# An attention kernel on eight cores: the upper half of the row of maxima is copied by VectorE instead of ScalarE

**Trace summary.** The page is one execution under the profiler, slowest core; times in us unless marked ns, Lnnn a source line. Parts: engine busy times, 40 slices in busy tenths (PEclk is TensorE's granted clock), DMA queues, the critical chain, the costliest instruction groups (busy, mean ns, idle before and its releaser), DMA issues.

```text
span 905.5 us, 15618 instructions; the slowest of 8 cores (904.5 to 905.5 us)
## 1 busy us (share of the span) xinstructions
PE 843.5 (93%) x6132; PEld 390.3 (43%) x6132; DVE 644.0 (71%) x1183; ACT 533.8 (59%) x888; POOL 527.9 (58%) x321
## 2 busy tenths in 40 slices
PE   5899899899999999999989999998999999999997
PEld 2444466343333333334644435654333433343464
DVE  8788456887888788645677865578787878785433
ACT  6477633276676667675646774324676667667633
POOL 7422333399888988863311233334989888988400
PEclk9799999799999999999999999996999999999999
DMA  4000000000000000000100000000000000000001
GB/s 111 1 0 1 12 13 0 1 2 1 2 1 2 13 2 1 2 1 12 24 13 12 1 1 1 0 1 1 2 2 1 1 1 2 1 1 2 1 12 35
DMA packets 3529, 6.65 MB, mean 7 GB/s; under 512 B 1280, under 2 KB 1536, under 8 KB 3456
## 3 DMA queue, kind: packets, MB, share of 16 engines
q1 hardware_dynamic: 3232, 5.61, 2.6%
q10 hardware_dynamic: 224, 0.04, 0.0%
HBM read 3.56 MB, written 2.10 MB: 6 GB/s over the span
## 4 chain that ended last, share of the span: by engine, by line
PE 79%; DVE 12%; ACT 5%; issue 3%; POOL 1%; DMA 0%; ACTq 0%; DVEq 0%
PE acc L648 31%; PE work L648 29%; PE ring L648 18%; DVE mx L1443 4%; DVE mx L1499 2%; ACT probs L1219 2%; DVE y_pad L1561 1%; DVE c_pad L1565 1%; PE acc L975 1%; DVE y_pad L1552 1%; DVE keys L1704 1%; ACT coarse L1133 1%; DMA wi<-in_w_in 0%; ACT probs L1198 0%; ACT y_pad L1133 0%
## 5 line engine op out<-in xcount | busy, mean ns | idle before, releaser
L1219 ACT ACTIVATE probs<-work 128x512 f32<-128x512 f32 x512 | 281.1, 598 | 110.8 <-PE work L648 106.6
L648 PE MATMUL acc<-probs,pt_ct 64*64 64x512 f32 x2048 | 288.4, 602 | 6.4 <-ACT probs L1219 5.9
L1443 DVE TENSOR_REDUCE mx<-ring 128x1 f32<-128x512 f32 x320 | 211.5, 681 | 74.2 <-PE ring L648 73.6
L597 POOL TENSOR_TENSOR duos<-probs 128x1024 f32<-128x1024 f32 x90 | 211.8, 2354 | 68.4 <-ACT probs L1219 53.2
L648 PE MATMUL work<-x_in,keys 64*64 64x512 bf16 x1024 | 171.5, 387 | 12.3 <-ACT probs L1219 11.7
L1443 DVE TENSOR_REDUCE mx<-work 128x1 f32<-128x512 f32 x192 | 130.3, 678 | 25.3 <-PE work L648 25.3
L648 PE MATMUL ring<-keys,x_in 64*64 64x512 bf16 (+1 forms) x576 | 113.4, 401 | 10.0 <-DVE mx L1443 8.2
L648 PEld LDWEIGHTS work<-x_in,keys 64*64 64x64 bf16 x1024 | 58.6, 107 | 109.5 <-issue 53.7
L648 PEld LDWEIGHTS acc<-probs,pt_ct 64*64 64x64 f32 x2048 | 84.4, 133 | 43.9 <-ACT probs L1219 29.8
L648 PE MATMUL work<-y_pad,w 128*128 128x512 f32 x288 | 87.2, 434 | 2.2 <-DVE y_pad L1552 2.2
L1499 DVE TENSOR_REDUCE mx<-ring 128x1 f32<-128x512 f32 x116 | 76.1, 687 | 17.3 <-PE ring L648 16.5
(11 more groups left out here) (169 smaller groups left out, 1108.0 us busy)
## 6 DMA issues: line engine op xcount, KB each, us to landing
x_in<-in_x SPq DMA_DIRECT2D x8, 256.0 KB, 4.2
out<-quads SPq DMA_DIRECT2D x16, 128.0 KB, 2.3
pc<-in_w_c SPq DMA_DIRECT2D x1, 576.0 KB, 4.8
pc<-in_w_c2p SPq DMA_DIRECT2D x1, 288.0 KB, 5.2
pc<-in_w_c2c SPq DMA_DIRECT2D x1, 288.0 KB, 5.8
idn<-in_ident SPq DMA_DIRECT2D x1, 64.0 KB, 5.6
wi<-in_w_in ACTq DMA_DIRECT2D x1, 32.0 KB, 4.2
proj_v<-in_w_v SPq DMA_DIRECT2D x2, 16.0 KB, 3.8
```

Source lines behind the costliest of these rows:

```text
L597: nc.gpsimd.tensor_tensor(duos[:, :, :], *halves, ALU.add).then_inc(duo_ready, 1)
L648: return nc.tensor.matmul(o, a, r, start=start, stop=stop)
L1219: nc.scalar.activation(probs[:, t % 8, :], score_bank(c, t), ACT.Exp).then_inc(exp_done, 1)
L1443: v.tensor_reduce(mx[:, par, lt, kc:kc + 1], bank, AX.X, ALU.max).then_inc(max_done, 1)
```

**Starting point.**

| | before |
|---|---|
| median of 3 runs | 937.43 us (908.27 to 994.89) |
| the profiled execution's time | 907.38 us |
| its span, slowest of 8 cores | 905.5 us (904.5 to 905.5) |
| granted TensorE clock, mean of the span | 0.969 (0.972 on one core) |
| PE busy | 843.5 us (93%) |
| DVE busy | 644.0 us (71%) |
| ACT busy | 533.8 us (59%) |
| POOL busy | 527.9 us (58%) |
| chain that ended last | PE 79%, DVE 12%, ACT 5%, issue 3%, POOL 1% |

**Task.**

```python
def _L1_conv_ref(x, ...):
    def pam(x, wq, bq, wk, bk, wv, bv, gamma):
        N, Cc, H, W = x.shape
        L = H * W
        xf = x.reshape(N, Cc, L)
        q = jnp.einsum('oc,ncl->nlo', wq, xf) + bq
        k = jnp.einsum('oc,ncl->nol', wk, xf) + bk[:, None]
        energy = jnp.einsum('nlo,nom->nlm', q, k)
        attn = jax.nn.softmax(energy, axis=-1)
        v = jnp.einsum('oc,ncl->nol', wv, xf) + bv[:, None]
        out = jnp.einsum('ncm,nlm->ncl', v, attn).reshape(N, Cc, H, W)
        return gamma * out + x
    p = bn_relu(conv3x3(x, w_pam1), ...)
    p = pam(p, wq, bq, wk, bk, wv, bv, gamma_pa)
    p = bn_relu(conv3x3(p, w_pam2), ...)
    c = bn_relu(conv3x3(x, w_cam1), ...)
    c = cam(c, gamma_ca)
    c = bn_relu(conv3x3(c, w_cam2), ...)
    return jnp.einsum('oc,nchw->nohw', w_out, p + c) + b_out[None, :, None, None]
```

**Modification.** VectorE copies rows 64 to 65 in the steps that prepare chunks 1 to 7 of an image, at a new token `g`; ScalarE copies rows 0 to 1 there, and both halves for chunk 0. TensorE waits for a further semaphore, `upper_row_in`, before it writes into the bank of the row again and before the first score tile of a chunk. VectorE's order in a step also has one unit between the two splits, where it had both splits in a row (`z u y u` for `z y u u`).

```diff
@@ -125,7 +125,7 @@
 PE_STEP1 = ("P1 x x p x x x w x w x x w x S x w A x x w x T x w x x w x x w x x w x m x w x x w x x w x x w x x w "
              "r x x w")
 ACT_STEP1 = "e k e e e e e e e e e e e e e e e e e e e e y e e e e e e e e e r e e"
-DVE_STEP1 = "u u k u u u u u u u u n0 u c u u n1 u n2 u n3 u u u u u u u u u z y u u u f u u u u u"
+DVE_STEP1 = "u u k u u u u u u u u n0 u c u u n1 u n2 u n3 u u u u u u u u u z u y u u f u u u u g u"
 
 
 PE_LAST1 = ("P1 x x p x x x w x w x x w x S x w A x x w x T x w x x w x x w x x w x m x w x x w x x w x x w x x w "
@@ -311,6 +311,7 @@
         mx_ready = sem("mx_ready")
         row_ready = sem("row_ready")
         row_in = sem("row_in")
+        upper_row_in = sem("upper_row_in")
         scores_ready = sem("scores_ready")
         exp_done = sem("exp_done")
         probs_used = sem("probs_used")
@@ -678,6 +679,9 @@
                 elif kind == "row":
 
                     pe.wait_ge(row_in, step_no(b, 1, c) + 1)
+                    if c:
+
+                        pe.wait_ge(upper_row_in, b * (NCH - 1) + c)
                 elif kind is not None:
 
                     pe.wait_ge(max_done, tile_no(b, 1, c, kind + 1 + 2))
@@ -1182,9 +1189,9 @@
 
                 act.wait_ge(row_ready, step_no(b, layer, c) + 1)
                 if layer:
-                    for h in (0, C):
-                        last = nc.scalar.copy(q1[h:h + 2, chunk(c)], row_bank(c)[h:h + 2, :])
-                    last.then_inc(row_in, 1)
+                    if c == 0:
+                        nc.scalar.copy(q1[C:C + 2, chunk(c)], row_bank(c)[C:C + 2, :])
+                    nc.scalar.copy(q1[0:2, chunk(c)], row_bank(c)[0:2, :]).then_inc(row_in, 1)
                 else:
                     nc.scalar.copy(qs[32:34, c % 3, :], ring[MX_COL:MX_COL + 2, bank, :]).then_inc(row_in, 1)
 
@@ -1645,6 +1652,10 @@
                         split_mix(b, c, (0,) if kind == "y" else (1,))
                     elif kind == "y":
                         split_mix(b, c)
+                    elif kind == "g" and nxt:
+
+                        dve.wait_ge(row_ready, step_no(b, 1, c + 1) + 1)
+                        v.tensor_copy(q1[C:C + 2, chunk(c + 1)], row_bank(c + 1)[C:C + 2, :]).then_inc(upper_row_in, 1)
                     elif kind == "f" and nxt:
                         finish_max(b, 1, c + 1, 1 - par)
```

**Forecast.** TensorE was taken to bound the second layer's attention, at 93% of the span. From 908 us, minus 3 (middle), plus 5.6 (step's end), minus 1.4 (ScalarE) gave about 909 us, range 899 to 917 us.

**Effect.** New time over old: 1.0057, so slower.

| | before | after |
|---|---|---|
| median of 6 runs each | 908.65 us | 914.31 us |
| ratio, with its 95% interval | | 1.0057 (1.003 to 1.0084) |
| the profiled execution's time | 907.38 us | 914.07 us |
| its spans by core | 904.5 to 905.5 us | 909.8 to 912.2 us |
| granted TensorE clock | 0.969 | 0.970 |

The change makes the kernel 0.57% slower, little but clear of the noise. A few executions of either kernel run at a lower clock, and the ratio leaves them out. The mean clock is nearly the same in the two profiles (0.969 and 0.970), so it explains nothing. The forecast was 909 us, with no change worth the name; 914.31 us lies within its range of 899 to 917 us.

What follows compares the result with a forecast made beforehand.

Steps and rivals of the forecast that it cites:

- Where the change acts, and how the loss would come about: Second layer's attention, step's end: VectorE's copy delays the last reduction, so its ring bank, probability products and numerator copy come later.
- The size of that loss: Step's end: VectorE's copy, costed at about 0.6 us, loses 0.4 us a step, 5.6 us over 14.
- The middle of the step: At the `y_pad` split, one reduction later: TensorE's 0.54 us wait can shrink, gaining 0.2 us a step, 3 us over 14.
- ScalarE's relief: Step's end: ScalarE's exponentials come 0.58 us earlier and save TensorE perhaps 0.1 us a step, 1.4 us in all.
- The strongest way to the other side, 892 us: Reductions do not bind at the step's end; TensorE gains 0.54 us mid-step and 0.58 us at the end, 15.7 us.

**Why the prediction was wrong: VectorE's copy cost a full step 0.76 us, not 0.4.**

The main cause of the measured 0.57% is VectorE's time at the end of a step. Two kinds of step have to be told apart. Each core makes the moved copy 14 times, once a step. In 12 of them, the full steps, reductions of the maxima stand behind it on VectorE; in the 2 that prepare an image's last chunk, the short steps, none does. With a copy of the same size on VectorE that nobody reads and that no score tile waits for, full steps took 30.87 us, as with the real one; without it, and all else the same in these steps, they took 30.11 us. The 0.76 us, 12 times, are 9.1 us; smaller gains take back 3.6 us. (Before, a full step took 30.29 us and the whole kernel 908.65 us; after, 30.87 us and 914.31 us.)

- **Where the change acts, and how the loss would come about: right.** The prediction said that VectorE's copy delays the reduction behind it, that this reduction frees a ring bank late, and that the probability products and ScalarE's numerator copy follow. The trace after shows just this: the reduction starts at 267.06 us, the unit that needs its bank at 267.80 us with 0.53 us of waiting, the numerator copy at 269.15 us. It is not the first score tile's wait for the copy: with the copy that nobody reads, the first two score tiles went ahead of its end, the unit behind them waited 0.98 us for the same reduction, and the step was as long.
- **The size of that loss: wrong, and this is the step that failed.** The copy was costed at about 0.6 us, like VectorE's other 512-column reads, and 0.4 us in each of 14 steps was to be lost, 5.6 us. It took 0.83 us, and the loss was 0.76 us in each of 12 steps, 9.1 us. The copy lasts 0.69 us and did not overlap its neighbours. Two reductions of 0.68 us start 0.60 us apart; the copy starts 0.71 us after the reduction in front, and the next reduction 0.72 us after the copy. The Trainium skill, "VectorE: DVE Perf Modes", section "Two Vector instructions with no wait between them", gives as a model that an instruction is held until every earlier one has finished if it reads from another start quadrant (a quadrant is a group of 32 partitions) than the last instruction that read that memory, or writes to another than the last that wrote there. The trace agrees: the copy works on partitions 64 and 65, the reductions from partition 0, and the copy starts 0.03 us behind the end of the reduction in front, the next reduction 0.03 us behind the end of the copy. The unread copy, on partitions 96 and 97, kept the same distances within 0.01 us. No run put the copy on partitions from 0, so that the partitions are the reason is read, not tried.
- **The middle of the step: too high.** 0.2 us a step, 3 us in all, were forecast from the new order of the splits. With that order alone a full step was 0.07 us shorter and the kernel took 907.72 us (ratio 0.9994, 0.9984 to 1.0004). TensorE's wait of 0.54 us for a reduction had become one of 0.55 us for the `y_pad` split.
- **ScalarE's relief: too low in sum.** 0.1 us a step, 1.4 us in all, were forecast for 14 equal steps. A full step gained 0.11 us, which is the forecast size, but by another way than the one given: all of it came with the upper copy put first while ScalarE still made both, and the removal of the upper copy gave nothing more (30.11 us with it and without it). The 2 short steps gained 0.73 us each, 0.59 us by the removal (29.11 us with it, 28.52 us without) and 0.14 us with the order of the two (29.25 to 29.11 us, the latter with the unread copy on VectorE, behind which nothing stands there). Together this is 2.8 us. The prediction did not set the short steps apart.
- **The sum by measured terms.** A full step: -0.07 (order of the splits) - 0.11 (ScalarE) + 0.76 (VectorE's copy) = +0.58 us. A short step: -0.14 - 0.59 = -0.73 us. 12 x 0.58 - 2 x 0.73 = 5.5 us; measured are 5.7 us. The prediction's sum was +1.2 us from 908 us. Of the 4.3 us between 1.2 and 5.5, VectorE's copy makes 3.5 and the middle 2.2, and ScalarE takes back 1.4.
- **The strongest way to the other side, 892 us,** needed the whole of TensorE's wait in the middle to go, and the reductions not to bind at the step's end. In the middle 0.07 us went, and at the end the reductions do bind in 12 of 14 steps. In the 2 where none stands there, ScalarE's relief came in full: with VectorE's copy in these two alone, and the new orders of the splits and of ScalarE's two copies, the kernel took 904.90 us (ratio 0.9963, 0.9949 to 0.9977).

What was not tried: the halves exchanged, VectorE copying rows 0 to 1 and ScalarE rows 64 to 65. If the copy then overlapped its neighbours as reductions do, it would take about 0.6 us of VectorE's time instead of 0.83; that is an estimate from the starts above.

**What to carry to other kernels.**

An engine with 71% of busy time over the span can still set the pace in one stretch: look whether its instructions stand back to back there, and who fills the buffers that they free. Cost a moved instruction by the distances from start to start that its like has in the trace, not by those of its neighbours: here a like stood in the trace before, the `c_pad` split, which works on partitions 64 to 127. It starts 0.71 us after the reduction in front and what follows 0.71 us after it, where reductions follow each other after 0.60 us:

```profile
256.87 0.68 DVE L1443 TENSOR_REDUCE mx<-work 128x1 f32<-128x512 f32 x1
257.58 0.69 DVE L1565 TENSOR_TENSOR c_pad<-ring,c_pad 64x512 fp32r<-64x512 f32 x1
258.29 0.75 DVE L1561 SCALAR_TENSOR_TENSOR y_pad<-ring,bv_g,y_pad 64x512 fp32r<-64x512 f32 x1
```

And count the steps by kind: where a loop's last pass lacks the work that makes an engine busy, a move that loses in the others can win in that one.

**What the runs showed of the hardware.**

- On VectorE a 2x512 copy from a bank on partitions 64 and 65 between two reductions on 128 partitions costs 0.83 us, by which the starts of the two reductions move apart (from 0.60 to 1.43 us). That is 0.14 us more than its duration of 0.69 us. A 128x512 reduction between its like costs 0.60 us at a duration of 0.68 us. The kind of instruction alone does not decide it: of two `TENSOR_TENSOR` instructions of 0.69 us, one on all partitions (269.77 us in the kernel after) lets the next reduction start after 0.60 us, and one on partitions 64 to 127 (259.61 us) after 0.71 us.

```profile
269.77 0.69 DVE L1497 TENSOR_TENSOR wnum<-acc,upper_lower 128x512 f32<-128x512 f32 x1 [0.82 <-ACT upper_lower L1158]
270.37 0.68 DVE L1450 TENSOR_REDUCE mx<-work 128x1 f32<-128x512 f32 x1
```

- ScalarE does the like. A copy to partitions 0 and 1 of 0.57 us lets the next exponential start after 0.48 us (262.97 to 263.45 us), an overlap of 0.09 us. The Trainium skill, "ScalarE: Activation LUTs", section "What ACT_TABLE_LOAD costs", gives about 93 ns as the overlap of activations in a row; the trace agrees, though one of the pair is a copy. Where the copy to partitions 64 and 65 comes last (two copies of 1.16 us from 263.62 us) there is no overlap, and the exponential starts 0.03 us behind its end. In the kernel with the upper copy first, a step of 30.2 us was 0.11 us shorter. That the partitions are the reason is read from the two orders, and was not tried apart.
